# Attention with queries on the partitions, probabilities turned by DMA and TensorE, in a fused graph network kernel

**Profiler page.** How to read it: one execution, slowest core, us unless ns; L and a number is a source line. 1 busy time by engine, 2 the same in 40 slices (tenths; PEclk the granted TensorE clock), 3 DMA queues, 4 the chain that set the end, 5 groups by cost and what they waited for, 6 DMA issues and landing times.

```text
span 1242.6 us, 28831 instructions
## 1 busy us (share of the span) xinstructions
PE 1148.4 (92%) x10832; PEld 746.1 (60%) x10832; DVE 894.6 (72%) x2782; ACT 811.3 (65%) x1377; POOL 383.8 (31%) x358
## 2 busy tenths in 40 slices
PE   3889999789788989999999999999999999887997
PEld 2446666645343347677777777777776777675442
DVE  5456656545756978888888888888888884477776
ACT  3555655355443368888888888888888889834000
POOL 1100000020100125555555555555555556600000
PEclk9989999879979989999999999999999999987999
DMA  4099999510025300020200201002002000010000
GB/s 157 28 250 250 238 253 233 109 48 1 0 84 204 85 1 2 2 53 2 52 2 2 53 2 41 13 2 53 2 2 70 2 2 2 1 70 1 21 21 25
DMA packets 86979, 75.79 MB, mean 61 GB/s; under 512 B 70840, under 2 KB 76624, under 8 KB 84560
## 3 DMA queue, kind: packets, MB, share of 16 engines
q1 hardware_dynamic: 86864, 74.24, 22.9%
HBM read 38.58 MB, written 10.49 MB: 39 GB/s over the span
## 4 chain that ended last, share of the span: by engine, by line
PE 49%; DVE 5%; ACT 2%; issue 2%; POOL 1%; DMA 1%; DVEq 0%; SPq 0%; ACTq 0%
PE PS L687 8%; PE PS L677 8%; PE PS L671 7%; PE PS L672 7%; PE PS L652 7%; PE PS L689 4%; PE PS L448 4%; DVE X L1431 3%; ACT arena L949 1%; PE PS L751 1%; PE PS L661 1%; POOL arena L417 1%; DMA arena<-qk_scratch 1%; ACT arena L948 1%; PE PS L675 0%
## 5 line engine op out<-in xcount | busy, mean ns | idle before, releaser
L417 POOL TENSOR_TENSOR arena<-arena 128x512 f16<-128x512 f32 x256 | 300.7, 1175 | 317.1 <-ACT arena L949 316.9
L1325 DVE CUSTOM_DVE_ANT_0 arena<-PS,MASK 128x512 bf16<-128x512 f32 x464 | 316.1, 686 | 86.9 <-issue 83.8
L948 ACT ACTIVATE arena<-PS 128x512 f32<-128x512 f32 x512 | 306.7, 599 | 70.0 <-PE PS L677 27.0
L448 PE MATMUL PS<-arena 128*128 128x512 f16 (+4 forms) x1584 | 325.3, 356 | 13.8 <-DVE ZC L1097 3.8
L949 ACT ACTIVATE arena<-PS 128x512 f16<-128x512 f32 x512 | 303.9, 594 | 0.0
L448 PEld LDWEIGHTS PS<-arena 128*128 (+1 forms) x1584 | 142.4, 101 | 180.0 <-issue 39.8
L687 PE MATMUL PS<-arena 128*128 128x129 f16 x2048 | 247.5, 221 | 2.0 <-POOL arena L417 1.3
L689 PE MATMUL PS<-arena 128*128 128x65 f16 x2048 | 233.8, 193 | 0.0
L677 PEld LDWEIGHTS PS<-identb,MASK 128*128 128x128 bf16 x2048 | 152.0, 98 | 106.0 <-issue 0.3
L1342 DVE TENSOR_TENSOR arena<-arena 128x512 f16<-128x512 f32 x256 | 183.8, 718 | 29.3 <-ACT arena L949 29.1
L677 PE MATMUL PS<-identb,MASK 128*128 128x128 bf16 x2048 | 198.0, 219 | 0.0
(11 more groups left out here) (155 smaller groups left out, 1100.3 us busy)
## 6 DMA issues: line engine op xcount, KB each, us to landing
arena<-adj SPq DMA_DIRECT2D x16, 1024.0 KB, 7.4
arena<-qk_scratch SPq DMA_DIRECT2D x48, 256.0 KB, 5.0
MASK<-arena SPq DMA_DIRECT2D x16, 512.0 KB, 7.5
qk_scratch<-arena SPq DMA_DIRECT2D x16, 512.0 KB, 3.4
arena<-w_ffn SPq DMA_DIRECT2D x1, 2056.0 KB, 9.1
X<-x SPq DMA_DIRECT2D x2, 1024.0 KB, 7.2
y<-X SPq DMA_DIRECT2D x16, 128.0 KB, 1.7
arena<-w_gnn SPq DMA_DIRECT2D x1, 1536.0 KB, 6.5
```

The source lines that it names most:

```text
L417: nc.gpsimd.tensor_tensor(PL[b], PF[b], PH[b], ALU.subtract).then_inc(pl_ready[b], 1)
L448: last = pe.matmul(ps, left(a, k), right(b, k), start=(n == 1), stop=(n == 3 * KD), skip_group_check=True)
L948: act.activation(PF[j % 4], ps, ACT.Exp, scale=SCALE)
L1325: dve.tensor_tensor_reduce(out=MJUNK[b], in0=PS[MAX_BANKS[b]][:, :], in1=MASK[:, i, c * C:(c + 1) * C], scale=1.0, scalar=-3e38, op0=ALU.a ...
```

**Starting point.**

- three timed runs: 1242.08, 1242.26, 1245.81 us
- the profiled execution: its own time 1244.36 us, its span 1242.6 us
- TensorE matmul busy: 1148.4 us (92%)
- VectorE busy: 894.6 us (72%)
- ScalarE busy: 811.3 us (65%)
- GpSimd busy: 383.8 us (31%)
- share of the chain of waits that is TensorE's: 49%
- mean granted TensorE clock: 0.965 of full speed

**Computes.**

```python
x = x + _L0_gnn_ref(_layernorm(x), adj, ...)          # one head, scores h @ h.T
x = x + _L0_ffn_ref(_layernorm(x)[None], ...)[0]
x = x + _L1_gnn_ref(_layernorm(x), adj, ...)          # the stage that changes
x = x + _L1_ffn_ref(_layernorm(x)[None], ...)[0]

def _L1_gnn_ref(node_matrix, adjacency_matrix, Wks, Wqs, Wvs, Wo):   # N 2048, 8 heads, key width 64
    q = jnp.einsum('nd,hdk->hnk', node_matrix, Wqs)
    k = jnp.einsum('nd,hdk->hnk', node_matrix, Wks)
    v = jnp.einsum('nd,hdk->hnk', node_matrix, Wvs)
    scores = jnp.einsum('hqk,hmk->hqm', q, k) * kd ** (-0.5)
    scores = scores + IDENTITY_BIAS * eye - MASK_VAL * (1.0 - adj)
    att = jax.nn.softmax(scores, axis=-1)
    return jnp.einsum('hqm,hmk,hko->qo', att, v, Wo)
```

**Change tried.** The second attention is laid out anew. Queries lie on the partitions; one of 128 steps is one head and 128 queries with all 2048 keys. VectorE's pass adds the mask to the scores, stores them in SBUF and takes the exact maximum at once; ScalarE takes one exponential over the whole row, which also gives the row's sum. The probabilities now have to be turned before the product with V: columns 0 to 1535 as float16 halves by two DMA transposes, the last 512 columns in float32 by TensorE, with the halves formed from PSUM. GpSimd forms the low half of what the DMA turns. The V products move from ahead of the loop into its first three steps. Hardware loops in other stages become unrolled ones. The core of the diff, with the order of each engine's steps:

```diff
-        EARLY = 2
+        STEPS = H * NT
         LAG = 3
-        SHIFT = 7
+        V_AHEAD = (0, NT - 6, NT - 3, NT)
 ...
+            def turn_high_part(t):            # sync engine
+                if t == 0:
+                    for s in range(2):
+                        sp.wait_ge(v_psum[s], HT)
+                if t >= LAG:
+                    sp.wait_ge(heads_psum, t - LAG + 1)
+                sp.wait_ge(row_high, t + 1)
+                sp.dma_start_transpose(PAh[t % 3][:, 0:TURNED, :], PNh[t % 2]).then_inc(high_in[t % 3], 16)
+
+            def turn_low_part(t):
+                sp.wait_ge(row_low, t + 1)
+                sp.dma_start_transpose(PAl[t % 3][:, 0:TURNED, :], PNl[t % 2]).then_inc(low_in[t % 3], 16)
+
+            for t in range(STEPS):
+                turn_high_part(t)
+                if t >= 1:
+                    turn_low_part(t - 1)
+                if t % NT == 1 and 1 <= t // NT < H - 1:
+                    sp.wait_ge(row_scored, NCH * NT * (t // NT))
+                    load_stack(t // NT + 1)
+                if t == 4:
+                    load_weights(3, wo)
+            turn_low_part(STEPS - 1)
 ...
+            def row_low_part(t):              # GpSimd
+                pool.wait_ge(row_high, t + 1)
+                if t >= 2:
+                    pool.wait_ge(low_in[(t - 2) % 3], 16 * ((t - 2) // 3 + 1))
+                nc.gpsimd.tensor_tensor(PNl[t % 2], PF[t % 3][:, 0:TURNED * P], PNh[t % 2], ALU.subtract).then_inc(row_low, 1)
 ...
+            def row_scores(t):                # TensorE
+                h, i, s = t // NT, t % NT, t // NT % 2
 ...
+                for c in range(NCH):
+                    keys = slice(c * C, (c + 1) * C)
+                    if t > 0:
+                        pe.wait_ge(row_read, NCH * (t - 1) + c + 1)
 ...
+                    pe.matmul(PS[c][:, :], QD[s][:, nodes], KS[s][:, keys], start=True, stop=False, skip_group_check=True)
+                    last = pe.matmul(PS[c][:, :], QL[high, nodes], KS[s][high, keys], start=False, stop=(i // TPC != c),
+                                     skip_group_check=True)
 ...
+                    last.then_inc(row_scored, 1)
+
+            def row_turned(t):
+                pe.wait_ge(row_exp, t + 1)
+                if t >= 2:
+                    pe.wait_ge(turn_low, t - 1)
                 for q in range(TPC):
 ...
+                    last = pe.transpose(PS[TURN_BANKS[t % 2]][:, q * P:(q + 1) * P], PF[t % 3][:, j * P:(j + 1) * P], identf[:, :])
+                last.then_inc(turn_psum, 1)
+
+            def row_products(t):
+                h, a = t // NT, t % 3
 ...
+                if t >= 2:
+                    pe.wait_ge(heads_taken, t - 1)
+                pe.wait_ge(turn_low, t + 1)
+                pe.wait_ge(high_in[a], 16 * (t // 3 + 1))
+                pe.wait_ge(low_in[a], 16 * (t // 3 + 1))
                 for j in range(NT):
 ...
+                    for n, (p, d) in enumerate(((PAh, 0), (PAh, HD), (PAl, 0))):
+                        last = pe.matmul(PS[O_BANKS[t % 2]][:, 0:HD], p[a][:, j, :], V[:, j, h, d:d + HD],
+                                         start=(j == 0 and n == 0), stop=(j == NT - 1 and n == 2), skip_group_check=True)
+                last.then_inc(heads_psum, 1)
 ...
+            for t in range(LAG, STEPS):
+                row_scores(t)
+                row_products(t - LAG)
+                row_turned(t - 1)
 ...
+            def row_exps(t):                  # ScalarE
+                act.wait_ge(row_shift, t + 1)
+                act.activation(PF[t % 3], PF[t % 3], ACT.Exp, scale=SCALE, bias=RNEG[:, t % 4:t % 4 + 1],
+                               accum_out=RSUMS[:, t % 8:t % 8 + 1]).then_inc(row_exp, 1)
+
+            def row_high_part(t):
+                act.wait_ge(row_exp, t + 1)
+                if t >= 2:
+                    act.wait_ge(high_in[(t - 2) % 3], 16 * ((t - 2) // 3 + 1))
+                    act.wait_ge(row_low, t - 1)
+                act.activation(PNh[t % 2], PF[t % 3][:, 0:TURNED * P], ACT.Copy).then_inc(row_high, 1)
 ...
+            for t in range(STEPS):
 ...
+                row_exps(t)
+                row_high_part(t)
 ...
+                if t >= LAG - 1:
+                    turned_high(t - 1)
 ...
+            def row_maxima(t):                # VectorE
 ...
+                for c in range(NCH):
+                    dve.wait_ge(row_scored, NCH * t + c + 1)
+                    take_waits(c)
+                    dve.tensor_tensor_reduce(out=PF[t % 3][:, c * C:(c + 1) * C], in0=PS[c][:, :], in1=MASK[:, i, c * C:(c + 1) * C],
                                              scale=1.0, scalar=-3e38, op0=ALU.add, op1=ALU.max,
+                                             accum_out=RMX[:, t % 2, c:c + 1]).then_inc(row_read, 1)
+                dve.wait_ge(row_read, NCH * (t + 1))
+                own.add(dve.tensor_reduce(RMAXES[:, t % 2:t % 2 + 1], RMX[:, t % 2, :], AX.X, ALU.max))
+                own.wait()
+                if t >= 4:
+                    dve.wait_ge(row_exp, t - 3)
+                ts(RNEG[:, t % 4:t % 4 + 1], RMAXES[:, t % 2:t % 2 + 1], -SCALE, None, ALU.mult).then_inc(row_shift, 1)
 ...
+            for t in range(STEPS):
+                for v in values_ahead(t):
+                    values_low(v)
+                row_maxima(t)
+                if t >= LAG - 1:
+                    turned_low(t - 2)
+                    row_inverse(t - 2)
+                if t >= LAG:
+                    take_heads(t - LAG)
```

More of the change, by code:

```diff
@@ L33, in wait @@
         self.eng.wait_ge(self.sem, self.n)
[L35 to L42, removed]
 def product_pair(value):
@@ L328, in store_pair, with load_stack @@
                                      QKS[q][part]).then_inc(qk_stored[q], 16)
[L330 to L333, removed]
+            def load_stack(h):
+                s = h % 2
+                high, low = s * HD, HD - s * HD
+                for tile, at, q, part in ((KS[s], high, 1, 0), (KS[s], low, 1, 1), (QD[s], 0, 0, 0), (QD[s], HD, 0, 0),
+                                          (QL, high, 0, 1)):
+                    sp.dma_start(tile[at:at + HD, :], QK[q, part, h, :, :]).then_inc(stack_in[s], 16)
             store_pair(0)
@@ L337, in _ @@
                 sp.wait_ge(qk_stored[q], 33)
-            load_stack(0, 0)
-            with sp.Fori(1, H // 2) as pair:
+            load_stack(0)
+            for pair in range(1, H // 2):
                 store_pair(pair)
@@ L342, in _ @@
                 sp.wait_ge(qk_stored[q], 32 * H // 2 + 1)
[L343 to L351, removed]
+            load_stack(1)
+            def turn_high_part(t):
[19 more added lines that the diff above has]
+            turn_low_part(STEPS - 1)
+            sp.wait_ge(heads_psum, STEPS)
             load_weights(4, w_ffn1)
@@ L355, in _ @@
                 sp.dma_start(BSTAGE[row:row + NE, :], expert_biases).then_inc(small_in, 16)
-            with sp.Fori(0, NT) as t:
+            for t in range(0, NT):
                 sp.wait_ge(bias_read, t + 2)
@@ L395, in _ @@
                 nc.gpsimd.tensor_tensor(own_block, own_block, not_eye[:, :], ALU.mult).then_inc(eye_cleared, 1)
[L396 to L427, removed]
@@ L481, in _ @@
             xt, w = XT[0], W[0][1:]
-            with pe.Fori(0, NCH) as c:
+            for c in range(0, NCH):
                 for o in range(KD):
@@ L486, in _ @@
                                   lambda b, k: xt[b][:, k, bass.ds(c * C, C)]).then_inc(h_psum[o], 1)
-            with pe.Fori(0, QT) as it:
+            for it in range(0, QT):
                 for r in range(4):
@@ L513, in _ @@
                 edge_scores(s, range(NCH))
-            with pe.Fori(0, HT - 1) as it:
+            for it in range(0, HT - 1):
                 for s in range(2):
@@ L604, in _, with project_pair @@
             xt, w = XT[2], W[2][1:]
[L605 to L613, removed]
+            def project_pair(pair):
                 for q in range(2):
@@ L622, in project_pair @@
                                       lambda bb, k: xt[bb][:, k, c * C:(c + 1) * C]).then_inc(qk_psum, 1)
[L623 to L631, removed]
@@ L681, in products @@
-            def products(head, u, j):
-                pe.wait_ge(pl_ready[j % 4], u * 4 + j // 4 + 1)
-                for q in range(TPC):
-                    if j == 0 and q % 2 == 0:
-                        pe.wait_ge(att_read[q // 2], u + 1)
-                    o, at, rows = PS[O_BANKS[q // 2]], (q % 2) * VW, slice(q * P, (q + 1) * P)
-                    pe.matmul(o[:, at:at + VW], PH[j % 4][:, rows], V[:, j, head, :], start=(j == 0 and q % 2 == 0),
-                              stop=False, skip_group_check=True)
-                    last = pe.matmul(o[:, at:at + HD + 1], PL[j % 4][:, rows], V[:, j, head, 0:HD + 1], start=False,
-                                     stop=(j == NT - 1), skip_group_check=True)
-                last.then_inc(pv_done[j % 4], 1)
@@ L693, in attend @@
```

(208 more changed lines are left out.)

171 lines of the change are left out of this document (61 added, 110 removed).

**After the run.**

| | before | after |
|---|---|---|
| median | 1243.76 us (four runs, 1242.08 to 1245.81) | 1306.95 us (four runs, 1304.57 to 1323.91) |
| span of the profiled execution | 1242.6 us | 1307.1 us (its own time 1308.88) |
| weight load of the identity-bias product, first and last block, starts at | 447.6 and 1081.7 us | 403.8 and 1145.4 us |

What follows compares the result with a forecast made beforehand. The prediction took latency, through the in-order low transpose, to set a 5.5 us step: 453 + 128 x 5.5 = 1157, some 12 us drain and 155 us behind, about 1322 us. It predicted 1320 us, range 1235 to 1395.

Steps and rivals of the forecast that it cites:

- this latency: Second attention loop: one block's waits from first score to low-half landing set its step, about 5.5 us, not busy time.
- P: Time of one step (one block) of the changed attention loop, forecast at about 5.5 us.
- The equation: Low half lands at 8 + P + 4.8 us, TensorE wants it at 3P + 1.8; so 2P is about 11 us.
- The sum: Whole kernel: 453 + 128 x 5.5 = 1157, some 12 us to drain, 155 us behind; about 1322 us.
- 128 blocks at 4.56 us each in the kernel before: Old attention stage, 488 to 1072 us: TensorE busy all of its 584 us, in 128 blocks.
- The loop starts 35 us earlier, near 453 us: Stage ahead of the attention loop, 99 us: taking out the early maxima (48 VectorE passes of 0.69 us) saves 35 us.
- TensorE needs 1.8 us for the scores and 2.4 for products and transposes, 4.2 in all: TensorE per new step: eight score products 0.22 us apart take 1.8 us; V products and four transposes perhaps 2.4.
- 12 us to drain and 155 us behind: After the loop: some 12 us to drain the last blocks, then 155 us behind the attention stage.
- Holes may also cost clock: Attention loop: holes in TensorE's work may also cost clock; no size was given.
- The strongest other way: DMA transposes land sooner than in layer 0, without adjacency loads; step falls to busy time, 4.4 us: 1183 us; faster 0.16.
- Two rivals: For moving the low transpose ahead: DMA throughput, 1235 us or more; transpose latency as such or too few buffers, 1307 us.

**Why the prediction was right, and where its sum was not.**

The main cause of the measured outcome: the sync engine issues a block's low transpose only behind the next block's high transpose, so the low half reaches TensorE too late (TensorE waited 104.1 us for it), and the step of a block grows to 5.8 us although TensorE, the busiest engine, needs 4.5 us for it. With the low transpose issued in its own block's turn, and nothing else changed, the kernel took 1199.6 us in place of 1307.0: the order costs 107 us, and without it the change makes the kernel faster by 3.2%. Nearly all of that gain is the loop's earlier start (404.0 in place of 447.6 us); the loop itself then took 633.7 us, as long as the old one (634.1 us).

The prediction said that the step is set by this latency and not by busy time, and forecast 1320 us, slower. That held. Point by point:

- *A block's low half lands one step P and 4.8 us behind the issue of its high transpose (8 us after the block's first score); TensorE wants it 3P + 1.8 us after that score; so P is 5.5 us.* The chain of waits was right, and its parts were near: 7.6 us from the first score to the issue of the high transpose in the stretch that was followed, 1.43 us (median) for the issue ahead where 1.3 was forecast, 4.1 us for the low one's landing where 3.5 was forecast. The steps from the fourth block on (from 430.8 us) to the last (1145.4 us) took 714.6 / 124 = 5.76 us. But that 5.5 came so near is in part luck. The equation gives the step at which TensorE just never has to wait, and without a wait it would run on at the 4.2 us that the prediction gave it. Followed round, the wait closes a loop over three blocks, and with the prediction's own terms it is 8 + 4.8 + 2.4 = 15.2 us, 5.1 us a block and some 1270 us in the sum. Measured, three blocks took 16.6 us (median), 5.5 us a block. In the slower round that was followed (17.8 us from score to score) the issue ahead held the queue 2.7 us, and products and transposes took 3.4 us, since behind a hole (a stretch in which TensorE waits) the granted clock was at its lower level: the products alone took 2.72 us in place of 1.56. In 25 of the 128 blocks they took more than 2 us.
- *The sum has no term for the loads of each head's keys and queries, which share the sync queue.* With those of heads 2 to 7 left out the kernel took 1294.2 us, 13 us less.
- *128 blocks at 4.56 us each in the kernel before.* Wrong. I divided the stretch from 488 to 1072 us by all 128 blocks, but the loop of the kernel before ran from 447.6 to 1081.7 us: 634.1 us, 4.96 us a block. The changed loop took 741.6 us, so the loop lost 107.5 us, and not the 120 that the two wrong figures give.
- *The loop starts 35 us earlier, near 453 us.* The saving was 43.8 us, the start 403.8 us, because the loop before began at 447.6 and not at 488 us. The V products had moved into the first three blocks, which took 27.0 us, 9.0 each. Some 4 us of the saving were there before the second attention (a product of layer 0 that began at 264.6 us began at 260.2); how much the maxima, the V products and the unrolled loops gave each was not measured.
- *TensorE needs 1.8 us for the scores and 2.4 for products and transposes, 4.2 in all.* It needed 2.56 us for the scores and 1.9 us for the rest, 4.49 us where no hole disturbs them. The scores were mis-sized because products of 64 rows alternate with products of 128: with 128 rows throughout they followed each other by 0.22 us in place of 0.32.
- *12 us to drain and 155 us behind.* Measured 161.7 us, from the last block's identity-bias product to the end.
- *Holes may also cost clock.* The clock in the loop fell to 0.92, but with work added to TensorE that raised it to 0.98 the kernel took 1316.6 us, no less. The cost of the clock alone stays open.
- *The strongest other way: the transposes land sooner and the step comes down to 4.4 us, 1183 us.* They did land sooner than layer 0's larger ones (4.1 us after the issue in place of 5.2, medians), and the step stayed at 5.76 us. It came near this bound (4.85 us, 1199.6 us) when the low ones were issued sooner, and to 4.52 us when the loads of keys and queries in the same queue were left out as well (1165.5 us).

So the sum hit by errors that cancelled: start -49 us, loop +38 us (741.6 against 704), the part behind it -5 us. The terms add up to 1324 us (the prediction says about 1322), and 1324 - 17 = 1307 us. The forecast of the direction rested on a comparison that the wrong start and the wrong division both entered. By the measured figures the loop could take 634.1 + 43.8 = 678 us before the change loses, 5.3 us a block; 5.5 us was nearer to that than it looked.

Two rivals were taken away by the same reordered run: it moved the same 172.84 MB, at 178 in place of 152 GB/s in the loop, so the DMA's throughput was not the limit; and its transposes took as long to land (4.2 us), so neither was their latency as such. The loads of each head's keys and queries, which share the queue, cost 13 us in the order of the change and 34 us in the better one.

**What to carry to other kernels.**

Where a stage has no full engine, follow one block through every wait and add up the loop; then look at the in-order queues in it. An engine that issues transfers in program order holds back a transfer whose data are ready for as long as the one ahead of it waits for its own: put them in the order in which their data become ready, and count rare large loads in the same queue too (here they were left out, not moved to another queue, so what a move gives is not shown). Before dividing a stretch by the number of its steps, find the first and the last step in the trace.

**What the runs showed of the hardware.**

- A product of 64 contraction rows between products of 128 rows costs TensorE overlap: 512 columns followed each other by 0.32 us in place of 0.22, at full clock, and with 128 rows throughout by 0.22 us again; the weight load of each product then starts together with the product before it, and not 0.31 us after that one's start. The Trainium skill's page "TensorEngine Tiling (Array Packing)", section "Tiling Modes", says that changing the tiling mode drains TensorE. The runs agree with it if a 64-row product among 128-row ones is such a change, at 0.1 us for each; they do not show the drain itself.
- A DMA transpose of 128x1536 float16 held the issuing queue 1.4 to 1.8 us and landed 3.9 to 4.2 us after its issue (medians of the high and the low ones), at 152 as at 178 GB/s in the loop. The next low one behind a load of five 256 KB pieces (issued at 704.83 us) held it 5.29 us.
- In some holes the granted clock falls to its lower level, and the next work pays: it was 0.50 of full speed from 806 to 810 us, in a hole that began at 803.6, and the 48 products with V behind that hole took 2.72 us. They took 2.72 us behind a hole of 2.6 us as well (at 1137.63), and 1.56 us at full clock.
